# Expert 0's first half multiplied while image 3 is routed, with a split token-weight product, a 128-row mix for the small tile and new step orders

## The edit

Rows of expert 0's first 320 slots are loaded once image 2's rows are in the table, transposed (three tiles), and multiplied with W1 and W3 (early_up) behind the last round's rank product on TensorE; ACT and DVE make the hidden values (early_split). Image 3's rows go to slots counted down from slot 576, and the condition of the short cut includes that no expert's image 3 rows reach below slot 320. Expert 0's W2 is loaded and split during image 3. Expert 0 has a body of its own, with only the second half's first products, and the loop starts at expert 1. The token-weight product's second half goes from DVE to ACT, and its input comes in two loads. The small tile's mix contracts over 128 rows, not 32. The embedding waits for its inputs piece by piece. The orders of all five engines are new.

```diff
+    def body_begun(self):
+
+        steps = [("load_w2", 0), ("load_w2", 1), ("load_w13", 0), ("load_w13", 1)] + \
+                [("w2_split", w) for w in range(FT)] + [("up", f, 0) for f in range(FT)] + \
+                [("h_split", f, 0) for f in range(FT)]
+        for f in range(FT):
+            steps += [("up", f, 1)]
+            if f:
+                steps += [("h_split", f - 1, 1)]
+            if f in (1, 3, 5, 6, 7):
+                steps += [("w13_split", (1, 3, 5, 6, 7).index(f))]
+            if f == 2:
+                steps += [("take",)] + [("load_xe", n) for n in range(len(self.tiles))]
+        steps += [("h_split", FT - 1, 1)]
+        for n in range(len(self.tiles)):
+            steps += [("down", n), ("scatter", n), ("xe_turn", n)]
+            if n == 2:
+                steps += [("scatter_low", m) for m in self.twice]
+            if n < 3:
+                steps += [("w13_split", 5 + n)]
+        return steps + [("scattered",)]
 
...
                     walk(Walk(cut, cut.first, None))
-                    with eng.Fori(0, E - 1) as e:
+                    walk(Walk(cut, cut.body0, 0))
+                    with eng.Fori(1, E - 1) as e:
                         walk(Walk(cut, cut.body, e))
                     walk(Walk(cut, cut.last_body, E - 1))
...
+        def attention_over(need, who):
 
             need("pe", "rank", len(ROUNDS) - 1)
             need("dve", "slots", len(ROUNDS) - 1)
+            if who == "sp":
+                for n in range(EARLY_TILES):
+                    need("pe", "early_turn", n)
+            elif who == "dve":
+                for f in range(FT):
+                    need("dve", "early_split", f)
+            else:
+                for f in range(FT):
+                    need("dve", "early_up", f)
...
-                    sp.dma_start(xn[:, 0:DT, :], tok_sum.rearrange("(h p) i -> p h i", p=P)).then_inc(ready["tok_in"], 16)
-                    sp.dma_start(tokw[:, :, :], tok_weight.rearrange("(h p) d -> p h d", p=P)).then_inc(ready["tok_in"], 16)
+                    hf = at[0]
+                    if hf == 0:
+                        sp.dma_start(tokw[:, :, :], tok_weight.rearrange("(h p) d -> p h d", p=P)).then_inc(ready["tok_in"], 16)
+                    sp.dma_start(xn[:, hf, :], tok_sum[hf * P:(hf + 1) * P, :]).then_inc(ready["tok_in" if hf == 0 else "tok_in1"], 16)
...
+                elif kind == "early_load":
+                    n = at[0]
+                    o, r = SHORT.tiles[n]
+                    for f in range(HALF):
+                        need("act", "w13_split", f)
+                        need("pool", "w13_split", f)
+                    need.once(row_out[0], IMAGE_OUT * (B // 2))
+                    need.once(row_out[1], IMAGE_OUT * (B // 2 - 1))
+                    sp.dma_start(early_xe[0:r, n, :], xe_rows[ROW0 + o:ROW0 + o + r, :]).then_inc(ready["early_in"], 16)
...
+                elif kind == "w2_split":
+                    f = at[0]
+                    need("act", "w2_split", f)
+                    finish(pool.tensor_tensor(w2s[:, f, 1, :], raw2_half[f // HALF][:, f % HALF * D:(f % HALF + 1) * D],
+                                              w2s[:, f, 0, :].bitcast(F32), ALU.subtract), "pool", step)
...
+                    finish(ins, "act", step)
+                elif kind == "we_turn":
                     n = at[0]
                     need("pe", "we_turn", n)
...
+                    o, r = SHORT.tiles[n]
+                    need("pe", *step)
+                    finish(act.activation(xe_hi[0][:, :, o:o + r],
+                                          half_bank(step)[:, 0:DT * r].rearrange("p (h t) -> p h t", h=DT), ACT.Copy),
+                           "act", step)
+                elif kind == "early_up":
+                    f = at[0]
+                    width = SHORT.halves[0][1]
+                    if f == 0:
+                        act.preload_act_table_set("silu_and_others")
+                    need("pe", *step)
+                    for c in range(NC):
+                        need("dve", "mix", B - 2, c)
+                    if f > 1:
+                        need("dve", "early_up", f - 2)
+                    finish(act.activation(gate_flat[:, f % 2 * LANE:f % 2 * LANE + width], ps[CELL[step]][:, 0:width],
+                                          ACT.Silu), "act", step)
...
+                    if r in LATE or r + 1 in LATE:
+                        for f in range(HALF):
+                            need("act", "w13_split", f)
+                            need("pool", "w13_split", f)
+                    mine = taken[:, 0:n * E].rearrange("p (a c e) -> p a c e", a=1, e=E)
+                    ways = 2 if r in LATE else 1
+                    if r in LATE:
+                        dve.tensor_scalar(late_taken[:, 0:n * E], taken[:, 0:n * E], -2.0, None,
+                                          ALU.mult).then_inc(chain["dve"], 1)
+                        link.n += 1
+                    limit = late_below if r in LATE else below
+                    dve.tensor_tensor(limit[:, 0:ways * n * E].rearrange("p (k c e) -> p k c e", k=ways, e=E),
+                                      mine.to_broadcast([P, ways, n, E]),
+                                      row_end[:, 0:ways, :].rearrange("p k (a e) -> p k a e", a=1)
+                                      .to_broadcast([P, ways, n, E]), ALU.mult).then_inc(chain["dve"], 1)
...
+                    if r + 1 in LATE:
+                        link(ins)
+                        if r + 1 == LATE[0]:
+                            link(dve.scalar_tensor_tensor(late_base, row_end[:, 1, :], 1.0 / P, cum[:, r + 1, :],
+                                                          ALU.mult, ALU.add))
+                        ins = dve.scalar_tensor_tensor(late_cum[r + 1], cum[:, r + 1, :], -2.0, late_base, ALU.mult, ALU.add)
+                    finish(ins, "dve", step)
...
@@ -1634,9 +1843,9 @@
...
+                    if at[0] in LATE:
+                        near = late_below[:, 0:2 * n * E].rearrange("p (k s) -> p k s", k=2)
+                        link(dve.tensor_tensor(near, rank.rearrange("p (a s) -> p a s", a=1).to_broadcast([P, 2, n * E]), near,
+                                               ALU.is_le))
+                        link(dve.tensor_tensor(late_below[:, 0:2 * n * E], late_below[:, 0:2 * n * E],
+                                               half_bank(("rank", at[0]))[:, 0:2 * n * E], ALU.mult))
+                        in_row = late_below[:, 0:n * E]
+                        link(dve.tensor_tensor(in_row, in_row, late_below[:, n * E:2 * n * E], ALU.add))
...
+                elif kind == "early_turn":
+                    n = at[0]
+                    o, r = SHORT.tiles[n]
+                    need("act", *step)
+                    finish(dve.tensor_tensor(xe_lo[0][:, :, o:o + r],
+                                             half_bank(step)[:, 0:DT * r].rearrange("p (h t) -> p h t", h=DT),
+                                             xe_hi[0][:, :, o:o + r].bitcast(F32), ALU.subtract), "dve", step)
+                elif kind == "early_up":
+                    f = at[0]
+                    width = SHORT.halves[0][1]
+                    cols = slice(f % 2 * LANE, f % 2 * LANE + width)
+                    need("act", *step)
+                    if f > 1:
+                        need("dve", "early_split", f - 2)
+                    else:
+                        for hf in range(DT):
+                            for n in range(2):
+                                need("dve", "q_proj", B - 1, hf, n)
+                                need("dve", "k_proj", B - 1, hf, n)
+                        need("dve", "range", B - 1)
+                    finish(dve.tensor_tensor(dec_flat[:, cols], ps[CELL[step] + 1][:, 0:width], gate_flat[:, cols], ALU.mult),
+                           "dve", step)
+                elif kind == "early_split":
+                    f = at[0]
+                    need("act", *step)
+                    image3_projected(need)
+                    finish(h_low(SHORT, f, 0, f % 2 * LANE), "dve", step)
+
...
                                 ins = pe.matmul(bank[32 * j:32 * j + 32, cols], v48[:, e * HD:e * HD + 2 * HD],
-                                                att[0:r, i, j, 2 * hf + e, 0:r],
+                                                att[:, i, j, 2 * hf + e, 0:r],
                                                 start=False, stop=(e == 1), skip_group_check=True)
...
+                    if r in LATE:
+                        need("dve", "limits", r)
+                        ways.append((late_taken, late_cum[r]))
+                    for k, (marks, earlier) in enumerate(ways):
+                        to = bank[:, k * n * E:(k + 1) * n * E]
+                        pe.matmul(to, strict[:, :], marks[:, 0:n * E], start=True, stop=False, skip_group_check=True)
+                        for m in range(1, n):
```

(91 more changed lines are left out.)

503 lines of the change are left out of this document (292 added, 211 removed).

## The program it belongs to

```python
h = jnp.einsum('bhid,oi,od->bho', x, weighted_sum, weight)   # (4, 512, 256)
h = jnp.concatenate([h, txt], axis=1)                        # (4, 544, 256)
# attention on _layernorm(h): a scan over the rows
S = jnp.exp(gk_t)[..., None] * S + k_t[..., None] * v_t[..., None, :]
o_t = jnp.einsum('bhdv,bhd->bhv', S, q_t) * SCALE
# experts on xf = _layernorm(h) as (2176, 256); E = 8, K = 2
cap = max(1, math.ceil(T * K * CAP_FACTOR / E))              # 680
top_v, top_i = jax.lax.top_k(logits, K)
pos = jnp.sum(jnp.cumsum(oh.astype(jnp.int32), axis=0) * oh, axis=-1) - 1
kept = pos < cap
xe = jnp.zeros((E, cap + 1, D), x.dtype).at[experts, pos_safe].set(xf[tokens])[:, :cap]
h = jax.nn.silu(jnp.einsum('ecd,edf->ecf', xe, W1)) * jnp.einsum('ecd,edf->ecf', xe, W3)
ye = jnp.einsum('ecf,efd->ecd', h, W2)
out = jnp.zeros((T, D), x.dtype).at[tokens].add(wk[:, None] * yp)
```

## The kernel as it stood

| | us |
|---|---|
| median of 3 runs | 657.91 |
| lowest, highest run | 653.49, 659.52 |
| the profiled execution's own time | 653.13 |
| its span in the profile | 651.4 |
| PE busy, share of the span | 591.6 (91%) |
| DVE busy | 381.2 (59%) |
| ACT busy | 334.0 (51%) |
| POOL busy | 306.7 (47%) |

### Profiler output for the unedited kernel

How to read it: one execution, slowest core, us unless ns; L and a number is a source line. 1 busy time by engine, 2 the same in 40 slices (tenths; PEclk the granted TensorE clock), 3 DMA queues, 4 the chain that set the end, 5 groups by cost and what they waited for, 6 DMA issues and landing times.

```text
span 651.4 us, 14335 instructions
## 1 busy us (share of the span) xinstructions
PE 591.6 (91%) x5028; PEld 551.7 (85%) x5028; DVE 381.2 (59%) x992; ACT 334.0 (51%) x885; POOL 306.7 (47%) x370
## 2 busy tenths in 40 slices
PE   5999999999999979570899999999999999999991
PEld 5998889789877858450799999999999999999991
DVE  5656675787677857552483754737547375473630
ACT  3687677546756735130562644626446264462520
POOL 5002212114223456605367756677576775757322
PEclk9999999999999987855799999999999999999996
DMA  6992102022201100202627063360733607333012
GB/s 183 296 287 96 42 9 87 4 82 99 89 5 48 43 21 2 88 20 75 232 75 194 8 216 59 82 185 8 229 47 96 171 8 236 39 104 36 8 14 32
DMA packets 44486, 59.49 MB, mean 91 GB/s; under 512 B 5120, under 2 KB 33040, under 8 KB 44432
## 3 DMA queue, kind: packets, MB, share of 16 engines
q1 hardware_dynamic: 36752, 48.94, 24.2%
q0 software_dynamic: 7680, 9.86, 8.8%
HBM read 40.73 MB, written 18.05 MB: 90 GB/s over the span
## 4 chain that ended last, share of the span: by engine, by line
PE 85%; issue 4%; DVE 2%; ACT 2%; POOL 2%; another core or an unknown queue 2%; DMA 1%; SPq 0%; DVEq 0%; POOLq 0%; ACTq 0%
PE ps L1674 47%; PE ps L1723 13%; PE ps L1847 3%; PE ps L1902 3%; PE ps L1888 3%; PE ps L1718 2%; PE ps L1793 2%; PE ps L1883 2%; PE ps L1692 1%; PE ps L1895 1%; PE ps L1917 1%; PE ps L1863 1%; PE ps L1910 1%; POOL xe_rows L938 1%
## 5 line engine op out<-in xcount | busy, mean ns | idle before, releaser
L1674 PE MATMUL ps<-sb_xe_hi,sb_rounded 128*128 128x320 f32 (+1 forms) x1024 | 211.3, 299 | 0.0
L1674 PEld LDWEIGHTS ps<-sb_xe_hi,sb_rounded 128*128 128x128 f32 x1024 | 166.8, 189 | 3.7 <-issue 2.6
L1674 PE MATMUL ps<-sb_xe_lo,sb_rounded 128*128 128x320 f32 (+1 forms) x512 | 151.0, 295 | 0.0
L1244 DVE TENSOR_TENSOR sb_dec<-ps,sb_gate 128x320 f32<-128x320 f32 (+1 forms) x128 | 58.6, 458 | 69.2 <-ACT sb_gate L996 55.2
L1674 PEld LDWEIGHTS ps<-sb_xe_lo,sb_rounded 128*128 128x128 f32 x512 | 97.0, 189 | 0.0
L1723 PE MATMUL ps<-sb_rounded,sb_h_hi 128*128 128x256 f32 x512 | 94.3, 285 | 0.0
L996 ACT ACTIVATE sb_gate<-ps 128x320 f32<-128x320 f32 (+1 forms) x128 | 52.2, 408 | 75.9 <-PE ps L1674 75.4
L1723 PEld LDWEIGHTS ps<-sb_rounded,sb_h_hi 128*128 128x128 f32 x512 | 78.3, 188 | 0.0
L853 POOL DMA_INDIRECT out_rows<-sb_att,sb_s_token x40 | 61.6, 1541 | 31.7 <-DVE sb_att L1263 24.9
L1723 PE MATMUL ps<-sb_rounded,sb_h_lo 128*128 128x256 f32 x256 | 71.9, 281 | 0.0
L1255 DVE TENSOR_TENSOR sb_h_lo<-sb_dec,sb_h_hi 128x256 fp32r<-128x256 f32 x128 | 68.9, 538 | 0.0
(11 more groups left out here) (187 smaller groups left out, 1103.2 us busy)
## 6 DMA issues: line engine op xcount, KB each, us to landing
sb_x_in<-in_x SPq DMA_DIRECT2D x16, 512.0 KB, 5.0
sb_raw<-in_L_ffn_W SPq DMA_DIRECT2D x16, 512.0 KB
sb_x_in<-in_L_ffn_W SPq DMA_DIRECT2D x16, 512.0 KB
xe_rows<-sb_xr SPq DMA_DIRECT2D x3, 1457.5 KB, 15.6
sb_att<-xe_rows SPq DMA_DIRECT2D x32, 132.5 KB, 2.2
sb_xn<-in_L_ffn_W SPq DMA_DIRECT2D x8, 512.0 KB, 4.2
sb_h<-in_L_ffn_W SPq DMA_DIRECT2D x8, 512.0 KB, 4.9
out_rows<-sb_h SPq DMA_DIRECT2D x16, 128.0 KB, 1.7
```

Source lines behind the costliest of these rows:

```text
L1244: made(dve.tensor_tensor(dec_flat[:, cols], ps[2 * half + 1][:, 0:width], gate_flat[:, cols], ALU.mult), "dve", s)
L1674: ins = pe.matmul(out_ap, lhs, rhs, start=(i == 0), stop=(i == n - 1))
```

## A guess before measuring

TensorE was taken to bound the kernel, except while waiting between image 3's routing and expert 0. Terms -15.2 - 1.5 + 3 + 1 - 0.7 = -13.4 us gave 645 us, 8 times in 10 between 636 and 653.

## Measured

Slower: a run takes 0.64% more time than it did.

| | median us | lowest to highest | runs |
|---|---|---|---|
| before | 654.04 | 648.14 to 677.6 | 34 |
| after | 656.92 | 654.93 to 661.34 | 34 |

The ratio after/before is 1.0064, with a 95% interval of 1.0047 to 1.0081. The kernel became slower by 0.64%, about 4.2 us (0.0064 x 654.04). Ratios are made from undisturbed runs alone, so they are not exactly the quotients of the medians. The profiled execution after has a span of 656.5 us, 5.1 us over the 651.4 us of before.

The account below looks back on a forecast made before the run.

Parts of the forecast that it names:

- I count 1 us of delay for them and the new orders together: Image 3 and all engines' step orders: W2's eight low parts on POOL plus the reordering add 1 us in all.
- W2's split, 6 us on POOL: In image 3, W2's eight low parts move to POOL at 0.74 us each, 6 us of work.
- 3 us for the added work on the chain to the last slots: Ahead of the last slots: three DVE turns, a doubled rank product and small slot operations add an estimated 3 us.
- they end about when the rows land: In the gap before expert 0: 96 early matmuls, 19 us at the slow clock, finish about when the rows are loaded.
- -15.2 and -1.5 us behind the gap: Expert 0 behind the gap: moved first matmuls save 15.2 us, three of five transposed tiles about 1.5 us.
- -0.7 us at the start: Kernel start: two DVE products of 2.37 us, shared with ACT, save perhaps 0.7 us.
- The other side, at 661 us,: POOL's 6 us delay image 3 fully, early products wait, exposed code adds 10 us; slower by over 1%: chance 0.06.
- a chance of 0.82: Whole kernel: the forecast probability that the change makes it faster by over 1%.

## Review

### Why the prediction was wrong

Forecast was 645 us, within 636 to 653 us, from a sum of -13.4 us on the 657.91 us (three runs) then known for the kernel before. Over 34 runs the kernel before takes 654.04 us, and the changed one came out 4.2 us above it.

The main cause, shown by runs: **what came along with the early products cost more than they brought.** By the ratios the early products are worth -9.8 us, the side parts that serve them cost +6.9, and the new step orders +7.1. The numbers come from these runs:

- with the orders alone put into the kernel before it was 6.8 us slower (ratio 1.0104 [1.0073, 1.0135]);
- with everything but the orders changed it was 2.9 us faster (0.9956 [0.9906, 1.0006]), which is not clear of zero;
- with the old orders and without the early products it was 6.9 us slower (1.0106 [1.006, 1.0151]).

The three parts are differences of neighbouring runs, so that their sum is the measured +4.2 us by construction. The independent check is that the orders cost 6.8 us on the old kernel and 7.1 us on the changed one. The -9.8 and the +7.1 are uncertain by about 4 us each, and in opposite ways; by plain averages they are nearer -7 and +5. Of the 17.6 us between the forecast change (-13.4) and the measured one (+4.2), about 11 lie in what came along (14 us, where 3 + 1 - 0.7 = 3.3 had been counted, some of the 3 for the early products' own turns on VectorE) and about 7 in the early products (9.8, where 16.7 had been counted).

- **"I count 1 us of delay for them and the new orders together"** is the step that failed. It named W2's split on POOL and the new orders. The orders alone cost 6.8 us. Two losses are seen in their trace. From the scores of image 1 to those of image 2 it takes 75.4 us instead of 69.8, at a granted clock of 0.89 instead of 1.00, for almost the same matmuls (656 and 666). Of the 6.0 us by which image 2's scores are late, 2.1 are left at the rank product of the round before the last. Then, at a granted clock of 0.50 in both kernels, the last rank product stands 8.2 us behind that one instead of 5.1; the new list has steps of the last two tiles between the two. A reordering was priced at almost nothing because it adds no work; neither of these two losses adds any either. How they share the 6.8 us is open. The sum was also made only around the gap.
- **W2's split, 6 us on POOL.** Its size was right (0.70 us a part, forecast 0.74). That it would hardly delay was not borne out: in the run with the side parts alone the slots of image 2's rows stood 4.5 us later and the rank product of the round before the last 6.5 us later, and the same run was 6.9 us slower in all. That the split makes the delay was argued from its place in the trace, not tried alone.
- **3 us for the added work on the chain to the last slots.** Too small. In the side parts' trace the way from the rank product of the round before the last to the last slots grew from 8.2 to 12.2 us, by 4.0.
- **"they end about when the rows land"** failed as well, and is the larger part of what the early products fell short by. The products were priced right (19 us; they took 20.6 us, from 308.74 to 329.30). But they could begin only next to the last slots, at 308.74, and not where the pause began. One cause is a misread row: 291.64 us was taken for the last rank product, and was the one of the round before the last; the last one stood at 295.28, and the first transposes at 310.68. So the gap was 15.4 us and not 20. Of the 20.6 us of the early products TensorE stood 2.2 us for the counts of the last round, which VectorE took up 3.2 us late (314.56 to 317.80). The loads of the late rows began at 319.97 us and land in 2.2 us at the median, the first about 7 us before TensorE was done with the early half (329.3); then it stood 2.24 us more before the first late transpose. So the way from the last slots to the first late transpose grew by 9.0 us: 12.3 us before (298.43 to 310.68), 21.2 us after (310.32 to 331.52).
- **-15.2 and -1.5 us behind the gap** were right. From the first late transpose to the first product with W2 it is 16.2 us shorter, forecast 16.7. The 96 remaining products took 13.12 us, forecast 27.33 - 15.2 = 12.1.
- **-0.7 us at the start** was +0.6: ScalarE's half took 2.28 us for four pieces and began 0.65 us later than VectorE had, and the first transposes moved from 6.57 to 7.13 us.
- **The other side, at 661 us,** named the right kind of trouble: POOL's 6 us in image 3, waits for DVE and ACT, steps in the open that the pause had hidden. It had the delays that the side parts then showed, but not the cost of the orders. The two terms against the gain, 3 and 1 us, were estimates with no row of the place behind them, while the runs put what came with the early products at about 14 us (6.9 + 7.1); a chance of 0.82 left no room for that.

Two things are open: which of the reordered steps makes the clock fall, and how much of the orders' cost is the clock's. The new orders with one product of the embedding moved four steps later came out no faster (1.0157 [1.0126, 1.0188]), and the clock fell all the same, to 0.50 over 122 to 130 us.

### What to carry to other kernels

A change that comes with new orders on every engine should be split into its idea and its orders and each timed alone: here the idea was worth some -10 us (give or take 4), and its company some +14. When work is moved into a gap, price what must now stand ahead of it, and ask whether the moved work ends before what the gap was waiting for; here the first rows were there some 7 us before TensorE was free. Compare matmuls done in a stretch, not PE's busy time: 728 and 663 matmuls in the same 76 us looked like 95 and 96% busy. And follow a delay to the end of the path: with the new orders alone, 6.0 us of delay at one milestone were 2.1 at a later one, and another 3.1 came in elsewhere.

### What the hardware showed unexpectedly

**A train of GpSimd scatters can hold up other engines' waits.** While GpSimd issued ten row scatters back to back, one each 1.2 to 1.3 us, ScalarE and VectorE stood waiting for TensorE though it had finished. In the kernel before, TensorE ended a mix product at 271.0 us, ScalarE took it up at 278.80, and GpSimd's train ran from 263.99 to 277.01. After, the counts ended at 314.56 and VectorE took them up at 317.80, with ScalarE at 317.74; the train's last bar ended at 315.76. With the train moved elsewhere the first wait was gone (the product ended at 269.55 and was taken up at 269.62), with the train held the second was (317.44 and 317.48). Not each wait in a train is held: in the kernel before ScalarE still took up products at 267.90 and 269.52, and in after VectorE took up the last rank products at 309.03, both with the train under way. Which waits are held is not shown. The profile writes such waits as released by "remote", since it finds no event that fits. Waits of both kernels, with total us, times, longest, in the kernel before:

```profile
ACT sb_sq L1178 <- remote: 13.6, 3, 8.4
```

and after:

```profile
ACT sb_sq L1323 <- remote: 11.3, 3, 4.6
...
DVE sb_att L1695 <- remote: 8.5, 2, 6.0
...
DVE sb_raw L1821 <- remote: 7.5, 1, 7.5
```

All waits of this kind add up to 16.9 us before and 40.5 us after, not all of it on the path. A scatter's bar is not its end: the Trainium skill, "Perfetto Trace Analysis", section "DMA Instruction — SWDGE (GPSIMD)", says that such a bar ends when the last descriptor is generated, not when the data has moved. The trace agrees: the last bar ends at 315.76 and its packets still move until about 316.6 us, and the waiting engines go on 1.1 us later still. What holds the signals up is not shown. Code loading it is not, in one such stretch at least: in after, with VectorE waiting until 282.59, no instruction queue moved a packet between 276 and 289 us:

```profile
q0 software_dynamic: 448, 1.15, 25.7%
q1 hardware_dynamic: 139, 0.13, 2.9%
```

**A PE that looks busy can run at a lower clock.** In the stretch 114 to 124 us with the new orders alone, PE is busy 9.35 of 10 us and the granted clock is 0.66; before it is busy 9.00 us at 1.00, with 110 matmuls instead of 63:

```profile
114.00:124.00 10.00, 9.00 (x110) 7.27 (x108) 7.60 (x16) 5.89 (x17) 1.46 (x2) 1.00 0.01 3
```
```profile
114.00:124.00 10.00, 9.35 (x63) 6.89 (x60) 4.91 (x13) 3.88 (x12) 0.72 (x1) 0.66 0.01 3
```
